# Style stage of a transformer block: GpSimd adds the exponentials of two key chunks, TensorE sums those once per group of heads

## The chip, the cores and the metric

The kernel runs on one core of a Trainium2 chip. That core has TensorE (matrix products, written PE in the rows, with PEld for its weight loads), VectorE (DVE), ScalarE (ACT), GpSimd (POOL) and SyncE (SP), which here only issues transfers. The engines run their own instruction queues, each strictly in order, and wait for one another by semaphores. The metric is the device time of one execution in microseconds (us); less is better.

## What is computed

An 8 x 256 x 512 input goes through an attention layer, a cross attention and an MLP, and then through the style stage, which alone is touched here. In the style stage the 256 rows are channels and the 512 columns are positions, T = 512. With 16 heads of 16 channels:

```python
attn = jnp.einsum('bhqd,bhdk->bhqk', q * scale, k)
attn = jax.nn.softmax(jnp.where(kv_mask[:, :, None, :], attn, -jnp.inf), axis=-1)
mean = jnp.einsum('bhqk,bhkd->bhqd', attn, v)
ex2 = jnp.einsum('bhqk,bhkd->bhqd', attn, v * v)
std = jnp.sqrt(jax.nn.relu(ex2 - mean * mean))
xn = _masked_instance_norm(x, mask)
out = (xn * std + mean) * mask
```

So for each batch and head the softmax weights give a mean and a second moment of the values, and these scale and shift the normalised input.

## The kernel before

The attention and MLP stages come first. The style stage (`style_phase`) follows, with one step per batch b = 0 to 7. A step has 16 values of s, and each s has two half-steps i = 0 and 1. A pair s, i stands for two heads and one chunk of 128 keys; a group of heads hg takes two values of s and has two of its key chunks, i = 0 and 1, in the tile probs.

The order of the work on each engine is written out by hand. In each half-step TensorE runs `rescore_pair` (two products into ps_s with the row maxima already taken off), then `score_pair` for the maxima of the next batch (into ps_a, two halves in turn), then a part of `weigh` for the group finished two values of s before. `weigh` comes in two kinds: the values (is_sum False, into ps_m, first half-step) and the sums (is_sum True, into ps_d, second half-step), which multiply probs by the constant tile place and so add up the exponentials for the denominators. Each kind takes one key chunk i per s, so a group has two passes of sums. Projections of the next batch follow the second half-step: q0 at s = 0, k0 at s = 1, q1 at s = 8, k1 at s = 9, v0 at s = 11, v1 at s = 13.

ScalarE takes the exponentials out of ps_s (`exp_pair`, line 2007) and between them copies, sums squares, takes the logarithm of the denominators (`take_log`, s = 2), issues the transfers of the reciprocals (`write_recips`, s = 4; `place_recips`, s = 5) and takes the root at s = 11. VectorE reduces each score pair to maxima (`maxima`, line 2151) and between these runs recip_count (s = 2), the Newton chain of the reciprocals (newton_in and newton_out at s = 3, keep_recips at s = 4; lines 2184, 2189, 2196), two scales at s = 8 (line 2207), normalise, variance and clip (s = 9 to 11), and the split of the next inputs, xc_lo (line 2113, s = 12 and 15). These late passes in step b belong to batch b-1.

GpSimd in step b: keep_x and instance_stats of batch b-1, round_xc, put_together (xf times work, line 1938; plus mean, line 1941) of batch b-1, square_v of batch b+1, round_xc. SP issues transfers in a fixed order; at the end of step b stand the store of batch b-1, a wait until it has landed, and the load of xf for the next pass (`store`, `load_final`), and then step b+1 with the mask, the rows of q0 and k0 (`write_rows`) and their way back into the stacks (`place_rows`), which the score pair at s = 6 needs. After step 7 the last batch is finished in the tail.

Of the kernel before, what the change touches and what calls it, by code (L numbers as in the profile page):

```python
# [11 lines left out]
P = 128  # L12
# [1552 lines left out]
def style_phase(nc, made, x_in, context, keep, out, minus_lo):  # L1565
# [53 lines left out]
    with ExitStack() as ctx:  # L1619
# [44 lines left out]
        junk = square[:, 0, :]  # L1664
        xf = sb("xf", [P, CT, T])
        work = sb("work", [P, CT, T])
        keep_b8 = sb("keep_b8", [P, T], U8)
# [26 lines left out]
        rescored, exped, weighed = sem("rescored"), sem("exped"), sem("weighed")  # L1694
        values_summed = sem("values_summed")
# [17 lines left out]
        with nc.Block() as block:  # L1713
# [152 lines left out]
            def _(pool):  # L1866
# [68 lines left out]
                def put_together(b):  # L1935
                    pool.wait_ge(x_normed, CT * (b + 1))
                    pool.wait_ge(rooted, b + 1)
                    nc.gpsimd.tensor_tensor(xf[:, :, :], xf[:, :, :], work[:, :, :], ALU.mult
                                            ).then_inc(styled, 1)
                    pool.wait_ge(styled, b + 1)  # L1940
                    nc.gpsimd.tensor_tensor(xf[:, :, :], xf[:, :, :], mean[:, :, :], ALU.add
                                            ).then_inc(finished, 1)

                def step(b, par, first=False, second=False, tail=0):
                    pre = isinstance(b, int) and b < 0
                    if not first:
                        keep_x(b - 1, second)
                        instance_stats(b - 1)
                    if tail < 1:
                        round_xc(b + 2, 0, pre)  # L1950
                    if not first:
                        put_together(b - 1)
                    if tail < 2 and not pre:
                        square_v(b + 1, 1 - par)
                    if tail < 1:
                        round_xc(b + 2, 1, pre)

                step(-1, 1, first=True)
# [6 lines left out]
                step(B - 1, 1, tail=2)  # L1965
                keep_x(B - 1)
                instance_stats(B - 1)
                put_together(B - 1)

            @block.scalar  # L1970
            def _(act):
# [21 lines left out]
                def place_recips(b):  # L1993
# [555 lines left out]
```

## Time and profile before

| what | value |
|---|---|
| median of 3 runs | 1868.33 us (1866.65 to 1869.82) |
| profiled execution | 1860.64 us, span 1858.8 us |
| TensorE busy | 1606.5 us, 86% of the span |
| VectorE busy | 1158.1 us, 62% |
| ScalarE busy | 968.7 us, 52% |
| GpSimd busy | 328.1 us, 18% |

All durations come from the one profiled execution. In a row of the timeline the first number is the start in us from the beginning of the span, the second how long it lasted (of several instructions, from the first to the last), then engine, line and operation, what is written and what is read, and in brackets the idle time before it and what ended that. Products are pipelined, so a busy TensorE is not TensorE at its peak.

### The profile page before, as it was taken

How to read it: one execution, taken by the hardware profiler on the slowest of the kernel's cores; microseconds unless marked ns; L12 is line 12 of the kernel's file. 1: busy time of each engine (PE TensorE's matmuls, PEld its weight loads, DVE VectorE, ACT ScalarE, POOL GpSimd, SP SyncE). 2: the span in 40 equal slices, each digit the busy share in tenths (PEclk: the TensorE clock that was granted, in tenths of full speed). 3: DMA queues.
4: the chain of work that ended last, by engine and by line, in shares of the span. 5: the costliest groups of instructions: out<-in, count | busy, mean ns of one | idle time of the engine just before them, and what ended most of it. 6: DMA issues, size and time to landing. Idle time of an engine off the chain costs nothing. (4 is left out here: it accounts for less than half of the span.)

```text
span 1858.8 us, 32728 instructions
## 1 busy us (share of the span) xinstructions
PE 1606.5 (86%) x11072; PEld 1108.4 (60%) x11072; DVE 1158.1 (62%) x2293; ACT 968.7 (52%) x2061; POOL 328.1 (18%) x339
## 2 busy tenths in 40 slices
PE   5889888878888888778999999957999899899983
PEld 4777777767777777657888888932333333333320
DVE  5777777787877777664222222337787777768741
ACT  3666666665766666662111111104576566566673
POOL 4011111121111111122222222210121312212212
PEclk9999999989999999978999999977999999999996
DMA  6334443454544444522010002263565465556411
GB/s 207 67 99 103 101 99 101 114 144 117 140 117 115 119 119 108 159 103 85 35 35 35 34 34 66 74 137 75 130 167 141 119 166 137 135 135 160 112 44 59
DMA packets 139680, 197.29 MB, mean 106 GB/s; under 512 B 20416, under 2 KB 72264, under 8 KB 139560
## 3 DMA queue, kind: packets, MB, share of 16 engines
q1 hardware_dynamic: 134120, 180.79, 37.3%
q0 software_dynamic: 3104, 10.49, 1.9%
q10 hardware_dynamic: 2336, 4.46, 0.8%
q8 instruction: 70, 1.15, 0.3%
q14 instruction: 50, 0.41, 0.1%
HBM read 93.75 MB, written 42.73 MB: 73 GB/s over the span
## 5 line engine op out<-in xcount | busy, mean ns | idle before, releaser
L2151 DVE TENSOR_REDUCE style_mx<-style_ps_a 128x2 f32<-128x1024 f32 x256 | 308.8, 1221 | 55.8 <-PE style_ps_a L2350 53.7
L2007 ACT ACTIVATE style_probs<-style_ps_s 128x1024 f32<-128x1024 f32 x256 | 261.4, 1021 | 138.2 <-PE style_ps_s L2374 122.0
L455 ACT ACTIVATE attn_sc<-attn_sc,attn_neg_max 128x256 f32<-128x256 f32 x512 | 254.2, 500 | 77.2 <-DVE attn_neg_max L613 75.9
L1178 DVE TENSOR_TENSOR mlp_g_lo<-mlp_g,mlp_g_hi 128x512 fp32r<-128x512 f32 x64 | 51.7, 808 | 273.4 <-POOL mlp_g_hi L1066 273.4
L613 DVE CUSTOM_DVE_ANT_0 attn_sc<-attn_sc,attn_mask_add 128x256 f32<-128x256 f32 x512 | 208.3, 462 | 18.4 <-DVE attn_sc L602 0.2
L465 ACT ACTIVATE attn_probs_t<-attn_ps_t 128x1024 f32<-128x1024 f32 x128 | 130.7, 1021 | 158.3 <-PE attn_ps_t L822 157.9
L1127 ACT ACTIVATE mlp_g<-mlp_ps_h,mlp_b_col 128x256 f32<-128x256 f32 x128 | 53.7, 471 | 299.0 <-PE mlp_ps_h L1244 299.0
L602 DVE TENSOR_TENSOR attn_sc<-attn_ps_s,attn_mask_mul 128x1024 f32<-128x1024 f32 x128 | 155.6, 1216 | 82.7 <-PE attn_ps_s L810 60.0
L2374 PEld LDWEIGHTS style_ps_s<-style_q_stack,style_k_stack 51*128 51x128 f32 x512 | 48.8, 186 | 239.3 <-ACT style_probs L2007 206.5
L2374 PE MATMUL style_ps_s<-style_q_stack,style_k_stack 51*128 51x512 f32 x512 | 130.8, 507 | 38.5 <-ACT style_probs L2007 25.0
L822 PE MATMUL attn_ps_t<-attn_ident,attn_sc 128*128 128x128 f32 x1024 | 138.0, 279 | 19.0 <-ACT attn_probs_t L465 19.0
L1244 PE MATMUL mlp_ps_h<-mlp_y_hi,mlp_w_hi 128*128 128x256 f32 x512 | 146.8, 287 | 0.0
L1244 PE MATMUL mlp_ps_h<-mlp_y_hi,mlp_w_lo 128*128 128x256 f32 x512 | 145.3, 284 | 0.0
L1244 PE MATMUL mlp_ps_h<-mlp_y_lo,mlp_w_hi 128*128 128x256 f32 x512 | 145.1, 283 | 0.0
L2394 PE MATMUL style_ps_m<-style_probs,style_vv 128*32 128x512 f32 x1024 | 138.9, 615 | 0.0
L739 PE MATMUL attn_ps_p<-attn_y_hi,attn_w_hi 128*128 128x256 f32 x384 | 115.1, 300 | 27.5 <-ACT attn_x_ln L434 13.8
L2394 PE MATMUL style_ps_d<-style_probs,style_place 128*32 128x512 f32 x1024 | 138.1, 611 | 0.0
L2350 PE MATMUL style_ps_a<-style_k_stack,style_q_stack 49*128 49x512 f32 x512 | 112.4, 434 | 29.0 <-POOL style_ident L1875 16.6
L822 PEld LDWEIGHTS attn_ps_t<-attn_ident,attn_sc 128*128 128x128 f32 x1024 | 119.0, 144 | 21.0 <-issue 21.0
L739 PE MATMUL attn_ps_p<-attn_y_hi,attn_w_lo 128*128 128x256 f32 x384 | 110.6, 288 | 0.0
L739 PE MATMUL attn_ps_p<-attn_y_lo,attn_w_hi 128*128 128x256 f32 x384 | 110.3, 287 | 0.0
L810 PE MATMUL attn_ps_s<-attn_k_stack,attn_q_stack 96*128 96x256 f32 x512 | 89.2, 297 | 21.7 <-DVE attn_sc L602 21.3
(203 smaller groups left out, 3454.3 us busy)
## 6 DMA issues: line engine op xcount, KB each, us to landing
attn_q_stack<-attn_qk_hi SPq DMA_DIRECT2D x256, 64.0 KB, 2.1
attn_k_stack<-attn_qk_hi SPq DMA_DIRECT2D x240, 64.0 KB, 2.0
style_qk_rows<-style_qk_hi SPq DMA_DIRECT2D x28, 512.0 KB, 2.8
style_q_stack<-style_qk_rows SPq DMA_DIRECT2D x32, 384.0 KB, 6.8
style_k_stack<-style_qk_rows SPq DMA_DIRECT2D x32, 384.0 KB, 9.3
attn_q_stack<-attn_qk_lo SPq DMA_DIRECT2D x128, 64.0 KB, 2.0
x<-attn_x_res SPq DMA_DIRECT2D x16, 512.0 KB, 3.0
attn_k_stack<-attn_qk_lo SPq DMA_DIRECT2D x120, 64.0 KB, 2.0
```

Source lines behind the costliest of these rows:

```text
L455: nc.scalar.activation(sc[:, u % NS, h, t, :], sc[:, u % NS, h, t, :], ACT.Exp, bias=neg_max[:, u % NS, h, t:t + 1], scale=-1.0, accum_out ...
L465: nc.scalar.activation(probs_t[:, grp % 2, 2 * (u % 2):2 * (u % 2) + 2, :, :], ps_t[:, :, :, :], ACT.Copy).then_inc(probs_made, 1)
L602: nc.vector.tensor_tensor(sc[:, s, :, :, :].rearrange("p h t k -> p h (t k)"), ps_s[:, :, :, :].rearrange("p h t k -> p h (t k)"), mask_mu ...
L613: nc.vector.tensor_tensor_reduce(out=sc[:, s, h, t, :], in0=sc[:, s, h, t, :], in1=mask_add[:, t, :], scale=-1.0, scalar=3e38, op0=ALU.add ...
L739: ins = nc.tensor.matmul(out, l_slice(lhs[a], k), r_slice(rhs[w], k), start=(n == 0), stop=(n == 3 * steps - 1))
L822: ins = nc.tensor.transpose(ps_t[:, h, k, t * P:t * P + P], sc[:, u % NS, h, t, k * P:k * P + P], ident[:, :])
L1244: ins = nc.tensor.matmul(ps_h[:, m % 2, i, :], w[c][:, k, col:col + P], a[par][:, k, :], start=(n == 0), stop=(n == 3 * KT - 1))
L2007: nc.scalar.activation(probs[:, hg % 2, 2 * m:2 * m + 2, i, :], ps_s[:, :, :], ACT.Exp, scale=SCALE).then_inc(exped, 1)
L2151: nc.vector.tensor_reduce(mx[:, 2 * (m % 2) + i, m // 2 % 4::4], ps_a[:, half_of(b, key), :, :], axis=AX.X, op=ALU.max).then_inc(turn_read, 1)
L2350: ins = nc.tensor.matmul(ps_a[:, half_of(b, key), e, :], q_stack[64 * e:64 * e + K_SCORE, p, j, t * P:t * P + P], k_stack[64 * e:64 * e + ...
L2374: ins = nc.tensor.matmul(ps_s[:, e, :], k_stack[64 * e:64 * e + K_MAX, par, j, col:col + P], q_stack[64 * e:64 * e + K_MAX, par, j, :], st ...
L2394: ins = nc.tensor.matmul((ps_m, ps_d)[is_sum][2 * D * h:2 * D * h + 2 * D, :], lhs, probs[:, hg % 2, h, i, :], start=(half == 0 and i == 0 ...
```

## The change

GpSimd adds, for each s, the exponentials of the two key chunks (`add_pair`) into a new tile pair_sum, which has one buffer for each of the two values of s of a group. TensorE's sums read pair_sum and run once per group, at odd s only. GpSimd's order is written anew around the additions: addition s-1 stands at place s, addition 15 at s = 0 of the next step; square_v follows at s = 0, keep_x at s = 2, instance_stats at s = 8, round_xc at 10 and 14, put_together at 12 and 15, the second of these after addition 14. An addition waits until its exponentials are there and until the sum of the group before is done. To make room for pair_sum, den, rough, newton and recip_b share tiles with square, work and mean; so the two scales swap their order, the squaring of the mean waits for both, recip_count moves to s = 5, and some waits are added.

```diff
-        den = sb("den", [P, T])
-        rough = sb("rough", [P, T])
-        newton = sb("newton", [P, T])
-        recip_b = sb("recip_b", [P, CT, T])
+        pair_sum = sb("pair_sum", [P, 2, 2, T])
...
+        junk, den = square[:, 0, :], square[:, 1, :]
...
+        rough, newton, recip_b = work[:, 0, :], work[:, 1, :], mean
...
+                def add_pair(b, s, first=False):
+
+                    hg, m = s // 2, s % 2
+                    n_exped = counted_to(pool, PAIRS * b + 2 * s + 2)
+                    n_weighed = counted_to(pool, HG * b + hg)
+                    pool.wait_ge(ident_made, 1)
+                    pool.wait_ge(exped, n_exped)
+                    if not (first and hg == 0):
+                        pool.wait_ge(weighed, n_weighed)
+                    two = probs[:, hg % 2, 2 * m:2 * m + 2, :, :]
+                    nc.gpsimd.tensor_tensor(pair_sum[:, m, :, :], two[:, :, 0, :], two[:, :, 1, :], ALU.add
+                                            ).then_inc(pair_added, 1)
+
                 def step(b, par, first=False, second=False, tail=0):
...
+                    for s in range(STEPS):
+                        if s > 0:
+                            add_pair(b, s - 1, first)
+                        elif not first:
+                            add_pair(b - 1, STEPS - 1)
+                        if s == 0 and not first:
+                            square_v(b, par)
+                        if s == 2 and not first:
+                            keep_x(b - 1, second)
+                        if s == 8 and not first:
+                            instance_stats(b - 1)
+                        if s == 10 and tail < 1:
+                            round_xc(b + 2, 0)
+                        if s == 12 and not first:
+                            put_together(b - 1, 0)
+                        if s == 14 and tail < 1:
+                            round_xc(b + 2, 1)
+                        if s == 15 and not first:
+                            put_together(b - 1, 1)
...
+                add_pair(B - 1, STEPS - 1)
                 keep_x(B - 1)
                 instance_stats(B - 1)
-                put_together(B - 1)
+                for l in range(2):
+                    put_together(B - 1, l)
...
-                def place_recips(b):
+                def place_recips(b, first=False):
 
                     act.wait_ge(recips_written, DMA * (b + 1))
+                    if not first:
+                        act.wait_ge(finished, b)
...
                 def square_mean(b, first=False):
-                    act.wait_ge(scaled, 2 * b + 1)
+                    act.wait_ge(scaled, 2 * b + 2)
...
-                    nc.vector.tensor_tensor((mean, work)[l][:, :, :], (raw_mean, raw_second)[l][:, :, :],
+                    nc.vector.tensor_tensor((work, mean)[l][:, :, :], (raw_second, raw_mean)[l][:, :, :],
                                             recip_b[:, :, :], ALU.mult).then_inc(scaled, 1)
...
-                        if s == 2 and late:
+                        if s == 5 and late:
                             recip_count(b - 1, second)
...
-                    if not is_sum:
+                    if is_sum:
+                        pe.wait_ge(pair_added, STEPS * b + 2 * hg + 2)
+                    else:
                         pe.wait_ge(exped, PAIRS * b + 4 * hg + 3 + i)
...
+                        rhs = pair_sum[:, h // 2, h % 2, :] if is_sum else probs[:, hg % 2, h, i, :]
...
+                            if is_sum and s % 2 == 0:
+                                return
```

## Rows read from the trace of the kernel before

**Rows 1.** Windows view, the style stage (columns in the first line)

```profile
core 0: us, PE busy (x) PEld busy (x) DVE busy (x) ACT busy (x) POOL busy (x), PEclk, DMA share, GB/s
...
1300.00:1858.00 558.00, 487.67 (x3264) 163.65 (x3262) 384.02 (x396) 352.37 (x432) 111.36 (x99) 0.96 0.49 126
```

**Rows 2.** Timeline, exponentials in half-steps with scores, then (step 7) without

```profile
1713.71 1.02 ACT L2007 ACTIVATE style_probs<-style_ps_s 128x1024 f32<-128x1024 f32 x1 [0.64 <-PE style_ps_s L2374]
...
1715.38 1.02 ACT L2007 ACTIVATE style_probs<-style_ps_s 128x1024 f32<-128x1024 f32 x1 [0.64 <-PE style_ps_s L2374]
...
1799.55 1.02 ACT L2007 ACTIVATE style_probs<-style_ps_s 128x1024 f32<-128x1024 f32 x1 [0.60 <-PE style_ps_s L2374]
...
1801.17 1.02 ACT L2007 ACTIVATE style_probs<-style_ps_s 128x1024 f32<-128x1024 f32 x1 [0.60 <-PE style_ps_s L2374]
```

**Rows 3.** Timeline, step 6 at s = 0: the sum, then q0's projection

```profile
1697.94 1.07 PE L2394 MATMUL style_ps_d<-style_probs,style_place 128*32 128x512 f32 x8
...
1698.94 0.50 PE L2317 MATMUL style_ps_a<-style_xc_hi,style_w_hi 128*128 128x512 f32 x1
```

**Rows 4.** Groups by form, GpSimd, 128x1024 (xcount, busy us, mean ns)

```profile
L332 POOL TENSOR_TENSOR attn_x_res<-attn_x_res,attn_bo_row 128x1024 f32<-128x1024 f32 x16 | 38.3, 2391 | 250.4 <-DMA attn_x_res<-x 130.2 <-DMA attn_x_res<-in_x 120.2
...
L1895 POOL TENSOR_TENSOR style_vv<-style_vv 128x1024 f32<-128x1024 f32 x7 | 13.3, 1893 | 46.1 <-DVE style_vv L2137 46.1
```

**Rows 5.** Timeline, GpSimd passes and VectorE beside them; a lone VectorE pass

```profile
1602.70 2.35 POOL L1938 TENSOR_TENSOR style_xf<-style_xf,style_work 128x1024 f32<-128x1024 f32 x1 [9.18 <-ACT style_work L2052]
1602.82 1.23 DVE L2151 TENSOR_REDUCE style_mx<-style_ps_a 128x2 f32<-128x1024 f32 x1
...
1603.96 2.17 DVE L2113 TENSOR_TENSOR style_xc_lo<-style_xc,style_xc_hi 128x1024 fp32r<-128x1024 f32 x1
...
1605.13 3.24 POOL L1941 TENSOR_TENSOR style_xf<-style_xf,style_mean 128x1024 f32<-128x1024 f32 x1
...
1845.49 1.22 DVE L2207 TENSOR_TENSOR style_work<-style_raw_second,style_recip_b 128x1024 f32<-128x1024 f32 x1
```

**Rows 6.** Timeline, sums at s=15 and next s=1, into steps 6, 7

```profile
1694.57 1.07 PE L2394 MATMUL style_ps_d<-style_probs,style_place 128*32 128x512 f32 x8
...
1702.96 1.06 PE L2394 MATMUL style_ps_d<-style_probs,style_place 128*32 128x512 f32 x8
...
1763.56 1.06 PE L2394 MATMUL style_ps_d<-style_probs,style_place 128*32 128x512 f32 x8
...
1770.32 1.06 PE L2394 MATMUL style_ps_d<-style_probs,style_place 128*32 128x512 f32 x8
```

**Rows 7.** Timeline, step 6: k0 rows, Newton passes, score at s=6

```profile
1707.19 0.36 SPq L1736 DMA_DIRECT2D style_qk_rows<-style_qk_hi  x1
...
1711.62 0.68 DVE L2184 TENSOR_TENSOR style_newton<-style_den,style_rough 128x512 f32<-128x512 f32 x1
...
1713.42 0.68 DVE L2189 SCALAR_TENSOR_TENSOR style_newton<-style_newton,style_rough 128x512 f32<-128x512 f32 x1
...
1715.16 0.68 DVE L2196 SCALAR_TENSOR_TENSOR style_newton<-style_newton,style_keep_b 128x512 f32<-128x512 f32 x1
...
1720.63 0.49 PE L2350 MATMUL style_ps_a<-style_k_stack,style_q_stack 49*128 49x512 f32 x2 [0.23 <-DMA style_k_stack<-style_qk_rows]
```

**Rows 8.** Timeline, step 7 and the tail: the store, the load, what follows

```profile
1817.56 0.59 SPq L1806 DMA_DIRECT2D out<-style_xf  x1
...
1820.83 0.41 SPq L1801 DMA_DIRECT2D style_xf<-x  x1
...
1822.58 1.06 PE L2394 MATMUL style_ps_d<-style_probs,style_place 128*32 128x512 f32 x8
...
1845.61 1.06 ACT L2048 ACTIVATE style_square<-style_mean 128x1024 f32<-128x1024 f32 x1 [13.67 <-DVE style_mean L2207]
```

**Rows 9.** Timeline, then windows (columns as rows 1): TensorE after a pause

```profile
1621.37 0.79 PE L2374 MATMUL style_ps_s<-style_q_stack,style_k_stack 51*128 51x512 f32 x2 [2.46 <-issue]
...
1620.00:1630.00 10.00, 8.63 (x30) 3.23 (x30) 2.45 (x2) 2.05 (x2) 2.98 (x2) 0.55 0.22 67
```

More of the change, by code:

```diff
@@ L1694, in style_phase @@
         rescored, exped, weighed = sem("rescored"), sem("exped"), sem("weighed")
+        pair_added = sem("pair_added")
         values_summed = sem("values_summed")
@@ L1933, in instance_stats, with put_together @@
                                             ).then_inc(rstd_made, 1)
[L1935 to L1939, printed above, removed]
+                def put_together(b, l):
+                    if l == 0:
+                        pool.wait_ge(x_normed, CT * (b + 1))
+                        pool.wait_ge(rooted, b + 1)
+                        nc.gpsimd.tensor_tensor(xf[:, :, :], xf[:, :, :], work[:, :, :], ALU.mult
+                                                ).then_inc(styled, 1)
+                        return
                     pool.wait_ge(styled, b + 1)
@@ L1942, in put_together @@
                                             ).then_inc(finished, 1)
-                def step(b, par, first=False, second=False, tail=0):
[L1945 to L1956, printed above, removed]
@@ L1958, in _ @@
-                step(-1, 1, first=True)
+                def add_pair(b, s, first=False):
+                    hg, m = s // 2, s % 2
+                    n_exped = counted_to(pool, PAIRS * b + 2 * s + 2)
+                    n_weighed = counted_to(pool, HG * b + hg)
+                    pool.wait_ge(ident_made, 1)
+                    pool.wait_ge(exped, n_exped)
[4 more added lines that the diff above has]
+                                            ).then_inc(pair_added, 1)
@@ L1959, in _ @@
+                round_xc(1, 0, True)
+                round_xc(1, 1, True)
                 step(0, 0, first=True)
@@ L2024, in take_log @@
                     if not first:
-                        act.wait_ge(refined, b)
+                        act.wait_ge(styled, b)
                     nc.scalar.activation(rough[:, :], den[:, :], ACT.Ln).then_inc(log_made, 1)
@@ L2081, in step @@
                             if s == 5:
-                                place_recips(b - 1)
+                                place_recips(b - 1, second)
                             if s in (4, 6, 7, 8):
@@ L2388, in weigh @@
                             pe.wait_ge(raw_copied, GROUPS * b + g)
-                    if i == 0 and is_sum and hg == 0 and not first:
+                    if is_sum and hg == 0 and not first:
                         pe.wait_ge(den_copied, b)
@@ L2393, in weigh @@
                             vv[:, par, 2 * half + i, 4 * g + h, :, :].rearrange("p d e -> p (d e)"))
[L2394 to L2397 removed]
+                        rhs = pair_sum[:, h // 2, h % 2, :] if is_sum else probs[:, hg % 2, h, i, :]
+                        ins = nc.tensor.matmul((ps_m, ps_d)[is_sum][2 * D * h:2 * D * h + 2 * D, :], lhs, rhs,
+                                               start=(half == 0 and (g == 0 if is_sum else i == 0)),
+                                               stop=(half == 1 and (g == GROUPS - 1 if is_sum else i == 1)))
                     if i == 1 and half == 1 and not is_sum:
                         ins.then_inc(values_summed, 1)
[L2400 removed]
+                    if is_sum:
                         ins.then_inc(weighed, 1)
@@ L2438, in _ @@
                 step(B - 1, 1, "last")
-                for i in range(2):
-                    for is_sum in range(2):
-                        weigh(B - 1, HG - 1, i, is_sum, 1)
+                weigh(B - 1, HG - 1, 0, 0, 1)
+                weigh(B - 1, HG - 1, 1, 0, 1)
+                weigh(B - 1, HG - 1, 1, 1, 1)
         nc.clear_and_free_semaphores(sems)
```

9 lines of the change are left out of this document (2 added, 7 removed).

## Prediction

> **What bounds the kernel now.** I read the table of stretches first. The style stage, about 558 us of the 1858.8 us span, has TensorE busy 487.67 us, VectorE 384.02, ScalarE 352.37 and GpSimd 111.36 at a granted clock of 0.96 [rows 1]. That looks like a stage bound by TensorE, and GpSimd looks free. Shares do not settle it, so I went to the timeline of single half-steps (step b has 16 values of s, each with two half-steps).
>
> In a plain half-step ScalarE's exponential takes 1.02 us, then ScalarE idles 0.64 us for the next rescored pair, which TensorE may only write once the exponential has left ps_s. Exponentials start 1.67 us apart [rows 2]. In the last step from s = 6 on, TensorE has no score pair to make, a good piece of work less per half-step, and the exponentials still start 1.62 us apart [rows 2]. So the plain half-step is a loop of exponential and rescoring, and TensorE work taken out of it returns at most 1.67 - 1.62 = 0.05 us. TensorE is the later one only where a projection follows the sum in the same half-step. At s = 0 the sum starts at 1697.94 and the projection of q0 at 1698.94 [rows 3]: there the sum costs 1.00 us.
>
> **What the removed sums give.** The change drops the sums of every even s and keeps one at every odd s. Of the six half-steps with a projection, only q0 (s = 0) and q1 (s = 8) lose a sum; k0, k1, v0, v1 stand at odd s. Steps 0 to 6 have projections. At most 7 x 2 x 1.00 = 14 us there, and 7 x 6 x 0.05 = 2.1 us from the other even s.
>
> **What the additions cost GpSimd.** 16 passes per batch over 128x1024 fp32 with two inputs. The nearest rows are the 16 additions of the same size at 2391 ns; the one cheaper row is the squaring, 1893 ns, which reads one tile twice; the dearest is 3.24 us [rows 4, 5]. I take 2.39 and a gap of 0.08 (1602.70 + 2.35 to 1605.13 [rows 5]); bounds 1.89 and 3.24. Per batch 16 x 2.47 = 39.5 us beside the 14 us it has now, in steps of about 70 us: it fits on average. The dependences are tighter: pair_sum has one buffer per half, so the additions of a group wait until the sum of the group before is done, and TensorE's queue stands behind each sum.
>
> **The step boundary (s = 15 to s = 1).** Let E be the end of the sum at s = 15, 1694.57 + 1.07 = 1695.64. The last sum of the batch follows at 1702.96 = E + 7.32 [rows 6]; without q0's sum it could start at E + 6.32. In the change GpSimd has three passes in that window: addition 14, the last pass over xf (put_together 1), addition 15. With 0.1 for the wait: 0.1 + 3 x 2.47 = E + 7.51, so the sum starts at about E + 7.53. The gain of q0 is gone and 0.21 is lost, in the five steps 2 to 6: +1.05 us. Steps 0 and 1 have no pass over xf there and keep 1.00 each: -2.0. Step 7 has no q0 and no k0: its window was 1770.32 - (1763.56 + 1.06) = 5.70 [rows 6], so 7.53 costs +1.83. Queued behind that sum are k0's projection and all later rescoring; ScalarE's copy of the denominators waits too. square_v moves behind addition 15 and ends near E + 9.4, before its reader at s = 2.
>
> **VectorE and GpSimd hold each other off.** At 1603.96 VectorE starts xc_lo, which reads two SBUF tensors, while GpSimd multiplies (1602.70 to 1605.05, an undisturbed 2.35). xc_lo ends at 1606.13, 1.08 after that pass; GpSimd's next pass starts at 1605.13 and takes 3.24 in place of 2.35. A lone two-input pass of VectorE takes 1.22 (1845.49). So each waited for the other's whole instruction [rows 5]. The reduce at 1602.82, which reads PSUM, kept its 1.23 beside the same pass [rows 5].
>
> Per step VectorE has three 0.68 us passes of this kind in the Newton chain (s = 3 and 4), two scales at s = 8, the variance at s = 10 and two xc_lo. The Newton chain decides: ScalarE's queue stands at write_recips until it is done, with the next exponentials behind it. Walked with E: newton_in was at E + 15.98 [rows 7]; GpSimd by then does keep_x (moved to s = 2), until about E + 17.5. newton_out meets addition 2, keep_recips meets addition 3. Each waits about 1 us, in all +3.5. If the two only shared the time, each would lose as xc_lo did per its length, (2.17 - 1.22) x 0.68 / 1.22 = 0.5, with recip_count (now after the chain) giving back 0.2: +1.3. No row shows which phases will meet, so I take +2.5, between them, for steps 1 to 7: +17.5 us. Bounds: 0 if none meets, 3 x 2.39 = 7.2 if each waits for a whole pass.
>
> The Trainium skill (SBUF — State Buffer, section "SBUF: two separate sides") calls this port pair an exclusive lock for the whole instruction, and counts a one-input VectorE pass in its two-port mode as well. By that rule the clip at s = 11 could be held too, up to 2.39 us in six steps, 14 us: about 1913 in place of the number below. No row here shows a clip beside a GpSimd pass.
>
> At s = 8 q1's sum is gone, but scale 0 can be held behind addition 7, and the score at s = 9 needs the reduce behind it. I give steps 1 to 6 nothing (bounds -1.00 and +1.2 each) and step 0 its 1.00. For the variance, on the way to the clip and the root, I take 0.5 x 6 = 3 us (bounds 0 and 2.4 each).
>
> **SP's queue.** The store of batch b-1 waits for the last pass over xf, now E + 4.96; the load of xf waits for the store (1817.56 to 1820.83, 3.3 us [rows 8]), and the mask, q0's and k0's rows stand behind. k0's rows left at 1707.19 = E + 11.55, and the k stack came 0.23 us late already [rows 7]. I estimate that k0's rows leave 1.5 to 2 us later; that lies beside the Newton delay, which ends at the same s = 6, so it costs nothing extra while that delay is there, and up to 1.5 x 5 = 7.5 us if it is not.
>
> **The tail.** Here one chain ends the kernel. The store of batch 6 stood at 1817.56, then the load at 1820.83, and behind it in ScalarE's and GpSimd's queues the moments and everything to the end [rows 8]. In the change that store waits for addition 14 and the pass over xf, which wait for the sum at s = 15 of the last step, 1822.58 + 1.06 = 1823.64 [rows 8]: + 0.1 + 2 x 2.47 = 1828.6. The chain starts 11.1 us later. Also the squaring of the mean began at 1845.61, 1.1 before the second scale ended (1845.49 + 1.22) [rows 5, 8]; with the scales swapped it waits for both: +1.1. Together +12.2 us, with nothing beside it to hide it. Addition 15 and the last sum end near 1832, inside that delay. Other edits (aliases, den, rough, recip_b, the waits on styled and finished) wait for things a step old: 0.
>
> **The sum.** -2.0 + 1.05 + 1.83 (boundary) - 1.0 (q1) - 2.1 + 17.5 + 3 + 12.2 = +30.5 us. The profiled execution took 1860.64 us (span 1858.8), so it would become 1891. It lies 7.7 us under the median 1868.33; on the median the forecast is 1899 us.
>
> **Rivals.**
> A, the removed sums come through. If VectorE and GpSimd rarely meet and additions cost 1.89, the boundary sum starts at E + 6.5: -2.0 - 0.83 x 5 + 0.8; q1 gives -7, the rest -2.1; the tail 11.7. Sum -2.7: 1865.6, and some us less if TensorE's hidden share in plain half-steps is over 0.05. It decides from a Newton delay under 0.2 us with SP's delay hidden. For it: GpSimd has room on average. Against: the 3.24 us row, and the tail, which no phase changes.
> B, TensorE's clock. After a pause of 2.46 us before 1621.37 the clock of the next 10 us was 0.55 [rows 9]. The walk leaves TensorE idle for 2 to 3 us at s = 5, behind write_recips. At 0.55 the 8.63 busy us would be 4.75 at full clock: up to 3.9 per step, 7 x 3.9 = 27: 1926.
> C, GpSimd bounds the loop. At 3.24 two additions and a sum take 2 x 3.32 + 1.06 + 0.2 = 7.9 against four half-steps, 6.7: +1.2 for some three windows a step, 25 us, and 2.5 x 6 at the boundary: about 1939.
> That the change does not do what it says would show as 16 sums per batch; its code leaves no room for that.
>
> **How the numbers follow.** Forecast (slower, terms as above, 1878 to 1915) 0.70; A 0.13; B 0.13; C 0.04. A run of this kernel can tell about 0.2% (3.7 us) from no change. A splits into 0.04 faster, 0.08 same and 0.01 slower; so slower 0.88. The range 1872 to 1930 takes in the forecast with its bounds and B, and leaves out A and C.
>
> **What would show it.** Sums halve to 512 and plain exponentials stay 1.6 us apart. TensorE waits for pair_added at s = 1, near 1.2 us. newton passes last over 0.68, some over 1.5, and write_recips comes 1 to 3.5 us later against s = 4. The store of batch 6 comes about 5 us after the sum at s = 15 of the last step, and the end some 11 us later than now after that sum. I am wrong if Newton passes stay at 0.68, if additions run under 2 us, if the clock falls in each step, or if plain half-steps shorten.

## The result: slower by 3%, and the profile after

| | before | after |
|---|---|---|
| median of four runs each | 1867.49 us | 1922.07 us |
| span of the profiled execution | 1858.8 us | 1920.2 us |
| TensorE, VectorE, GpSimd busy | 1606.5, 1158.1, 328.1 us | 1583.6, 1225.4, 640.1 us |

The ratio is 1.0303 (95% interval 1.0282 to 1.0324). The forecast was 1899 us in a range of 1872 to 1930: sign and range held, but it had +30.5 us where +54.6 came. The 1922 lies above the 1878 to 1915 that the prediction gave to its own account, and near the 1926 of rival B. What follows is mostly about the missing 24 us. (The median of before is that of the three runs shown above and a fourth, 1859.93.)

The page of the kernel after, the busy times and the group of the additions:

```profile
PE 1583.6 (82%) x10560; PEld 1105.3 (58%) x10560; DVE 1225.4 (64%) x2293; ACT 970.6 (51%) x2061; POOL 640.1 (33%) x467
...
L1957 POOL TENSOR_TENSOR style_pair_sum<-style_probs 128x1024 f32<-128x1024 f32 x128 | 313.2, 2466 | 211.0 <-PE style_ps_d L2425 176.0
```

An addition takes 2466 ns, near the 2391 of [rows 4], and GpSimd stood idle 211.0 us ahead of its additions: it had room. The table of stretches, over the style stage and then in 20 us of step 4 around s = 11, columns as in [rows 1]:

```profile
1300.00:1919.00 619.00, 470.05 (x2806) 161.12 (x2806) 452.02 (x400) 356.63 (x436) 412.84 (x223) 0.88 0.45 113
...
1620.00:1630.00 10.00, 6.34 (x38) 2.47 (x34) 8.65 (x8) 4.88 (x6) 6.90 (x6) 0.87 0.84 248
1630.00:1640.00 10.00, 8.84 (x52) 3.22 (x44) 7.77 (x7) 6.70 (x6) 5.43 (x3) 0.79 0.82 119
```

Against [rows 1] TensorE was busy 17.6 us less, VectorE 68.0 us more with nearly the same instructions (400 against 396), and the mean clock fell from 0.96 to 0.88. VectorE's groups of the style stage show which of its passes became longer:

```profile
L2179 DVE TENSOR_REDUCE style_mx<-style_ps_a 128x2 f32<-128x1024 f32 x230 | 276.9, 1219 | 51.0 <-PE style_ps_a L2378 50.4
L2251 DVE TENSOR_SCALAR style_xf<-style_xf,style_small 128x512 f32<-128x512 f32 x12 | 22.1, 1878 | 0.0
L2190 DVE TENSOR_SCALAR style_mx<-style_mx 128x64 f32<-128x64 f32 x15 | 15.8, 1055 | 1.3
L2217 DVE SCALAR_TENSOR_TENSOR style_work<-style_work 128x512 f32<-128x512 f32 x7 | 14.7, 2107 | 0.0
L2224 DVE SCALAR_TENSOR_TENSOR style_work<-style_work,style_keep_b 128x512 f32<-128x512 f32 x7 | 12.0, 1709 | 0.0
L2212 DVE TENSOR_TENSOR style_work<-style_square,style_work 128x512 f32<-128x512 f32 x7 | 10.1, 1450 | 0.0
L2263 DVE TENSOR_SCALAR style_work<-style_work 128x1024 f32<-128x1024 f32 x6 | 4.1, 677 | 0.0
```

Behind the first bar of a row stand the busy time in us and the mean of one pass in ns. The Newton passes (L2212, L2217, L2224) went from 682 each to 1450, 2107 and 1709, as foreseen. Two more were held that the prediction had not counted: normalise (L2251) and the doubling of the row maxima (L2190, only 64 elements in each partition). The reduce, which reads PSUM, and the clip (L2263) were not longer than before; in steps 1 to 6 no clip met a GpSimd pass.

The timeline of the kernel after: in step 4 the Newton chain, the doubling at s = 6, normalise and the doubling at s = 14, then the boundary from step 5 to 6, and the tail:

```profile
1588.83 2.38 POOL L1911 TENSOR_TENSOR style_xf<-style_xf,style_keep_b 128x1024 f32<-128x1024 f32 x1
...
1590.07 1.69 DVE L2212 TENSOR_TENSOR style_work<-style_square,style_work 128x512 f32<-128x512 f32 x1
...
1592.17 5.14 POOL L1957 TENSOR_TENSOR style_pair_sum<-style_probs 128x1024 f32<-128x1024 f32 x2 [0.97 <-PE style_ps_d L2425]
...
1592.81 2.29 DVE L2217 SCALAR_TENSOR_TENSOR style_work<-style_work 128x512 f32<-128x512 f32 x1
...
1596.16 1.70 DVE L2224 SCALAR_TENSOR_TENSOR style_work<-style_work,style_keep_b 128x512 f32<-128x512 f32 x1
...
1598.67 0.63 ACT L2068 ACTIVATE style_square<-style_xf 128x512 f32<-128x512 f32 x1 [3.51 <-DVE style_work L2224]
...
1602.98 0.20 DVE L2190 TENSOR_SCALAR style_mx<-style_mx 128x64 f32<-128x64 f32 x1
...
1621.33 4.72 POOL L1957 TENSOR_TENSOR style_pair_sum<-style_probs 128x1024 f32<-128x1024 f32 x2
...
1623.71 3.79 DVE L2251 TENSOR_SCALAR style_xf<-style_xf,style_small 128x512 f32<-128x512 f32 x2
...
1626.13 1.10 POOL L1888 TENSOR_SCALAR style_xc_hi<-style_xc 128x1024 fp32r<-128x1024 f32 x1
...
1628.69 0.79 PE L2378 MATMUL style_ps_a<-style_k_stack,style_q_stack 49*128 49x512 f32 x2 [2.59 <-DVE style_mx L2179]
...
1632.12 1.03 ACT L2035 ACTIVATE style_probs<-style_ps_s 128x1024 f32<-128x1024 f32 x1 [4.71 <-PE style_ps_s L2402]
...
1643.27 4.70 POOL L1957 TENSOR_TENSOR style_pair_sum<-style_probs 128x1024 f32<-128x1024 f32 x2 [0.64 <-PE style_ps_d L2425]
...
1643.90 1.80 DVE L2190 TENSOR_SCALAR style_mx<-style_mx 128x64 f32<-128x64 f32 x1
...
1730.32 1.06 PE L2425 MATMUL style_ps_d<-style_pair_sum,style_place 128*32 128x512 f32 x8
...
1738.70 1.07 PE L2425 MATMUL style_ps_d<-style_pair_sum,style_place 128*32 128x512 f32 x8 [0.90 <-POOL style_pair_sum L1957]
...
1872.00 1.07 PE L2425 MATMUL style_ps_d<-style_pair_sum,style_place 128*32 128x512 f32 x8
...
1877.95 0.41 SPq L1806 DMA_DIRECT2D out<-style_xf  x1
```

Newton_in met keep_x, the other two met the additions, and ScalarE stood 3.51 us. Then, at 1623.71, normalise began: its first pass met addition 9 (the second of the two that began at 1621.33) and took 2.61 us, its second met round_xc (1626.13) and took 1.26, together 3.79. The score reduces stand behind them in VectorE's queue, TensorE's next score waited 2.59 us for one, its two products then took 0.79 us where the two before that wait took 0.50, and ScalarE stood 4.71 us before its next exponential, where a plain half-step has 0.64 [rows 2]. The doubling of the maxima ran free at s = 6 (0.20 us; addition 4 began only behind it, at 1603.64) and was held at s = 14, where it began 0.63 us behind addition 12.

The account by places, from the starts of the exponentials (differences of first starts at each s, added over steps 1 to 6; tail from the start of the last exponential to the end of the span), in us. The columns after the second are kernels of the experiments below:

| s | before | after | order_only | early_all | early_no4 | early_no1 | early_no14 | early_no124 | group_4 |
|---|---|---|---|---|---|---|---|---|---|
| 0 | 35.7 | 24.6 | 35.8 | 24.6 | 24.6 | 24.6 | 28.4 | 27.3 | 35.1 |
| 1 | 33.1 | 37.5 | 33.1 | 33.0 | 33.0 | 33.0 | 32.9 | 33.0 | 32.9 |
| 2, 3 | 42.3 | 43.3 | 42.3 | 46.7 | 45.7 | 47.8 | 43.3 | 45.5 | 42.3 |
| 4, 5 | 51.1 | 69.1 | 50.2 | 57.3 | 61.5 | 44.0 | 48.5 | 46.3 | 50.9 |
| 6, 7 | 43.6 | 47.9 | 43.7 | 49.4 | 49.8 | 64.2 | 53.7 | 43.6 | 42.3 |
| 8 | 34.3 | 28.3 | 34.3 | 28.3 | 28.3 | 29.7 | 28.3 | 28.3 | 34.3 |
| 9, 10 | 50.9 | 53.5 | 50.9 | 53.4 | 53.5 | 53.0 | 53.4 | 55.2 | 50.9 |
| 11 | 37.9 | 60.9 | 37.9 | 63.1 | 37.9 | 64.0 | 37.9 | 37.9 | 59.4 |
| 12 to 14 | 73.5 | 81.1 | 73.6 | 83.6 | 77.0 | 81.1 | 79.7 | 77.3 | 74.7 |
| 15 | 26.5 | 20.5 | 27.5 | 20.5 | 20.5 | 20.5 | 29.4 | 27.8 | 29.5 |
| tail | 36.1 | 48.1 | 37.3 | 40.6 | 40.2 | 40.6 | 40.9 | 41.3 | 37.7 |

After less before, by places: s = 0 and 15, -17.1; s = 8, -6.0; s = 1 to 3, +5.4; s = 4 to 7, +22.3; s = 9 to 14, +33.2; the tail, +12.0; what lies ahead of the first exponential, step 0 and step 7, not in the table, +11.7 (4.7, 1.8 and 5.2). Together +61.5, against 61.4 between the two spans; the medians differ by 54.6. The 4.7 ahead of the first exponential need not be the change's: with and without additions, the first exponential starts anywhere from 1269.8 (before) to 1277.3 us (early_store, group_7).

### The profile page after: what moved, and what is told of

The parts are those of the page before. It is cut to its first block and busy times, and to the rows that moved or that the text cites. A ratio compares the mean times of both kernels' runs of the same rounds, so it can differ in the third digit from the quotient of the medians.

```text
span 1920.2 us, 32101 instructions
## 1 busy us (share of the span) xinstructions
PE 1583.6 (82%) x10560; PEld 1105.3 (58%) x10560; DVE 1225.4 (64%) x2293; ACT 970.6 (51%) x2061; POOL 640.1 (33%) x467
## 5 line engine op out<-in xcount | busy, mean ns | idle before, releaser
L1957 POOL TENSOR_TENSOR style_pair_sum<-style_probs 128x1024 f32<-128x1024 f32 x128 | 313.2, 2466 | 211.0 <-PE style_ps_d L2425 176.0
L2179 DVE TENSOR_REDUCE style_mx<-style_ps_a 128x2 f32<-128x1024 f32 x256 | 307.3, 1218 | 53.7 <-PE style_ps_a L2378 52.8
L2402 PE MATMUL style_ps_s<-style_q_stack,style_k_stack 51*128 51x512 f32 x512 | 136.3, 529 | 76.1 <-ACT style_probs L2035 72.3
L2378 PE MATMUL style_ps_a<-style_k_stack,style_q_stack 49*128 49x512 f32 x512 | 119.2, 461 | 50.6 <-DVE style_mx L2179 30.1
L2425 PE MATMUL style_ps_m<-style_probs,style_vv 128*32 128x512 f32 x1024 | 149.8, 661 | 0.2 <-issue 0.2
L739 PE MATMUL attn_ps_p<-attn_y_hi,attn_w_hi 128*128 128x256 f32 x384 | 116.0, 302 | 27.4 <-ACT attn_x_ln L434 13.1
L1066 POOL TENSOR_SCALAR mlp_g_hi<-mlp_g 128x512 fp32r<-128x512 f32 x64 | 41.6, 650 | 264.0 <-ACT mlp_g L1127 210.3
L332 POOL TENSOR_TENSOR attn_x_res<-attn_x_res,attn_bo_row 128x1024 f32<-128x1024 f32 x16 | 38.0, 2373 | 253.2 <-DMA attn_x_res<-x 132.0
```

The source lines that it names most:

```text
L739: ins = nc.tensor.matmul(out, l_slice(lhs[a], k), r_slice(rhs[w], k), start=(n == 0), stop=(n == 3 * steps - 1))
L1957: nc.gpsimd.tensor_tensor(pair_sum[:, m, :, :], two[:, :, 0, :], two[:, :, 1, :], ALU.add).then_inc(pair_added, 1)
L2179: nc.vector.tensor_reduce(mx[:, 2 * (m % 2) + i, m // 2 % 4::4], ps_a[:, half_of(b, key), :, :], axis=AX.X, op=ALU.max).then_inc(turn_read, 1)
L2402: ins = nc.tensor.matmul(ps_s[:, e, :], k_stack[64 * e:64 * e + K_MAX, par, j, col:col + P], q_stack[64 * e:64 * e + K_MAX, par, j, :], st ...
L2425: ins = nc.tensor.matmul((ps_m, ps_d)[is_sum][2 * D * h:2 * D * h + 2 * D, :], lhs, rhs, start=(half == 0 and (g == 0 if is_sum else i == 0)),
```

## The experiments

The theory of the prediction (H) is that VectorE and GpSimd hold each other off. Its rivals here are the new order with its shared tiles (O), GpSimd's own queue, which makes others wait whatever its passes touch (Q), and TensorE's clock. Within H the question was which of the held passes cost the time. The kernel before was run beside each, and ratios are to it.

**order_only.** All of the change but the additions: no GpSimd pass over probs, two passes of sums.

```diff
+    ADDED = ()
...
                     hg, m = s // 2, s % 2
+                    if hg not in ADDED:
+                        return
...
-                    if is_sum:
+                    one = is_sum and hg in ADDED
+                    if one:
```

> GpSimd adds nothing and TensorE sums both key chunks as before; the new order of GpSimd, the shared tiles, the swapped scales and the new waits stay. Theory H (GpSimd's additions hold VectorE's SBUF passes, and the store of batch 6 waits behind two additions): nothing is left to hold, the last pass over xf runs as soon as the root is there, so the time is that of before plus 1.1 for the swapped scales, 1866 to 1874. Rival O (the new order and the shared tiles are what costs): 1900 or more. Newton passes at 0.68 and normalise at 0.54 by H.

1868.26 us (8 runs), ratio 1.0009 (0.9993 to 1.0025). VectorE's groups of the style stage in this kernel:

```profile
L2255 DVE TENSOR_SCALAR style_xf<-style_xf,style_small 128x512 f32<-128x512 f32 x14 | 7.0, 542 | 6.9 <-POOL style_small L1935 6.9
...
L2228 DVE SCALAR_TENSOR_TENSOR style_work<-style_work,style_keep_b 128x512 f32<-128x512 f32 x7 | 4.8, 682 | 0.0
...
L2194 DVE TENSOR_SCALAR style_mx<-style_mx 128x64 f32<-128x64 f32 x15 | 2.9, 196 | 1.3
```

The new order and the shared tiles cost nothing in the steps; the tail is 1.2 us longer, where 1.1 was forecast for the swapped scales. These three rows are the undisturbed lengths. So O did not come: all of the loss comes with the additions and the single pass of sums.

**blank_pass.** Each addition is replaced by two constant fills of pair_sum on the same waits, which read no SBUF; together they take some 1.9 us (0.96 each), a little less than an addition. The denominators are then constants.

```diff
-                    nc.gpsimd.tensor_tensor(pair_sum[:, m, :, :], two[:, :, 0, :], two[:, :, 1, :], ALU.add
+                    nc.gpsimd.memset(pair_sum[:, m, :, :], 2.0).then_inc(pair_blank, 1)
...
+                    nc.gpsimd.memset(pair_sum[:, m, :, :], 2.0).then_inc(pair_added, 1)
```

> Each addition is replaced by two constant fills of the same tile, the second after the first, some 2.1 to 2.4 us together, which read no SBUF; the sums are so of constants and the output is wrong for that. Waits, order and the number of sums are those of the changed kernel. Theory H: VectorE's two-input passes are no longer held (0.68 and 1.22), s = 4 and s = 11 shrink by 3 to 4 us each per step; the gain of the removed sums (14) and the tail (10 to 12) remain: 1860 to 1875. Rival Q (GpSimd's queue is simply too slow for its place, the sums wait for it): as the changed kernel, 1915 to 1925.

1895.0 us (2 runs), ratio 1.0145 (1.0112 to 1.0179): between the two, so a miss for H as it stood (1860 to 1875) and for Q (1915 to 1925). VectorE's and GpSimd's groups show why:

```profile
L2256 DVE TENSOR_SCALAR style_xf<-style_xf,style_small 128x512 f32<-128x512 f32 x14 | 12.7, 948 | 9.7 <-POOL style_small L1933 9.7
L2195 DVE TENSOR_SCALAR style_mx<-style_mx 128x64 f32<-128x64 f32 x15 | 12.6, 843 | 1.3
...
L2240 DVE TENSOR_TENSOR style_work<-style_raw_second,style_mean 128x1024 f32<-128x1024 f32 x7 | 8.5, 1215 | 0.3 <-DVE style_max_row L2206 0.3
...
L2229 DVE SCALAR_TENSOR_TENSOR style_work<-style_work,style_keep_b 128x512 f32<-128x512 f32 x7 | 4.8, 680 | 0.0
...
L1963 POOL MEMSET style_pair_sum<- 128x1024 f32 x122 | 117.1, 960 | 13.1
```

Passes with two SBUF inputs (the scale, 1215 ns against 2087 in the kernel after; keep_recips, 680 against 1709) run free beside a fill: in steps 1 to 7 keep_recips began inside a fill each time. Passes with one SBUF input (normalise 948 against 542, the doubling 843 against 196) are held by a fill as well; a doubling that began some 0.08 us behind a fill ended just behind it, after 0.91 to 0.93. So there are two kinds of hold, and the Newton passes and normalise are of different kinds. TensorE's waits in the same kernel show a term that the Newton delay had covered:

```profile
PE style_ps_a L2383 <- DMA style_k_stack<-style_qk_rows: 15.7, 7, 3.4
```

With the Newton chain nearly free (newton_in 0.83 to 0.94 us beside keep_x), the score at s = 6 waited 2.1 to 3.4 us for k0's rows in each of steps 2 to 6. In SP's queue these stand behind the later store; with the pass over xf at s = 12, and so an earlier store, in the early_ kernels below the same wait came to 1.7 us once and to at most 1.0 else.

**groups_3_7.** Only head groups 3 and 7, whose sums stand beside the projections q1 and q0, are added by GpSimd; the second pass over xf stands at s = 13.

```diff
+    ADDED = (3, 7)
...
-                        if s == 15 and not first:
+                        if s == 13 and not first:
```

> Only the groups of heads 3 and 7 are added by GpSimd (4 additions per batch in place of 16); these are the groups whose even sum stands before the projections of q1 and q0. The others keep two passes of sums. The second pass over xf stands at s = 13 in every step. If the gain is 1.00 us at s = 0 and at s = 8 of the steps with projections (14 us) and H is right, almost no VectorE pass is held: 1852 to 1862 (ratio 0.992 to 0.997). If the removed sums give nothing there: 1866 to 1872. If one addition at s = 7 costs what scale 0 is held by: up to 1868.

1861.13 us (10 runs), ratio 0.9966 (0.9951 to 0.998): faster than before by 0.3%, inside the expected 1852 to 1862. The 1.0 us of q0 and of q1 come through in each step (s = 8 took 28.3 in place of 34.3 us). But s = 9 took 8.07 and 7.67 us in steps 2 and 5 in place of 5.0. The timeline of step 2:

```profile
1440.25 4.98 POOL L1961 TENSOR_TENSOR style_pair_sum<-style_probs 128x1024 f32<-128x1024 f32 x2 [22.20 <-PE style_ps_d L2430]
...
1442.87 3.44 DVE L2239 TENSOR_TENSOR style_work<-style_raw_second,style_mean 128x1024 f32<-128x1024 f32 x1
...
1447.50 0.50 PE L2382 MATMUL style_ps_a<-style_k_stack,style_q_stack 49*128 49x512 f32 x2 [2.09 <-DVE style_mx L2183]
```

Additions 6 and 7 end at 1440.25 + 4.98 = 1445.23, so with some 2.4 us each the second had just begun when the scale came, and the scale took 3.44 us: the addition and then its own 1.22.

**early_store.** In the last step alone the second pass over xf moves to s = 13, to free the tail.

```diff
-                        if s == 15 and not first:
+                        if s == (13 if tail == 2 else 15) and not first:
```

> The changed kernel, but in the last step alone the second pass over xf of batch 6 stands at s = 13, ahead of additions 13 and 14. Theory of the tail: the store of batch 6 leaves 8 to 11 us earlier against the sum at s = 15, and the end with it: 1911 to 1914. If the tail hangs on something else (the last sum, the reciprocals): 1920 to 1923.

1920.07 us (2 runs), ratio 1.028 (1.025 to 1.0309): a miss. The timeline at the end of the last step:

```profile
1872.27 2.36 POOL L1957 TENSOR_TENSOR style_pair_sum<-style_probs 128x1024 f32<-128x1024 f32 x1 [5.02 <-PE style_ps_d L2425]
1874.59 2.35 POOL L1944 TENSOR_TENSOR style_xf<-style_xf,style_mean 128x1024 f32<-128x1024 f32 x1
1876.90 2.35 POOL L1957 TENSOR_TENSOR style_pair_sum<-style_probs 128x1024 f32<-128x1024 f32 x1
1876.97 0.41 SPq L1806 DMA_DIRECT2D out<-style_xf  x1
```

At s = 13 the pass stands behind addition 12, and addition 12 waits for a sum (5.02 us). The tail fell by 6.1 us (48.1 to 42.0), but step 7, where the additions behind the pass came later, took 4.4 of them back (67.1 in place of 62.7). The place has to be ahead of addition 12.

**early_all.** The second pass over xf right behind the first, at s = 12, in every step. This is the base of the next four.

```diff
-                        if s == 15 and not first:
+                        if s == 12 and not first:
```

> The changed kernel with one move: in every step the second GpSimd pass over xf stands right behind the first, at s = 12, in place of s = 15, so that the batch is stored earlier and the boundary to the next step is free of it. If the tail's 12 us were the store that stands behind sum (15, 1) (4.88 us after it in the changed kernel) and the 0.9 us per step at s = 1 were GpSimd coming late out of that pass: tail 39 to 42 us in place of 49.7, s = 1 back to 5.5 us, 1904 to 1910 us in all. If both only move to the additions of s = 13 to 15, which then start later: 1916 to 1923.

1907.81 us (2 runs), ratio 1.024 (1.0207 to 1.0274). The tail fell from 48.1 to 40.6 us (counted from one exponential earlier, as the expectation does, from 49.7 to 42.2) and s = 1 from 37.5 to 33.0, as before the change. That settles both terms: the store behind the last sum, and GpSimd late at the boundary. At s = 2 to 5 it gained 8.4 us more, at s = 12 to 14 it lost 2.5.

**early_no4, early_no1, early_no14, early_no124.** From early_all, one to three head groups go back to two passes of sums, with no addition: group 4 (additions 8, 9, beside normalise), group 1 (2, 3, beside Newton), both, and both with group 2 (4, 5, beside the doubling at s = 6).

```diff
+    ADDED = (0, 1, 2, 3, 5, 6, 7)
```

> As early_all, but the additions of head group 4 (8 and 9, those that run beside the normalise of VectorE) are left out and the group is summed by TensorE in two passes as before. If the 3.5 to 4.1 us per step at s = 11 come from the normalise that GpSimd's additions hold (1878 ns in place of 540): normalise back to about 540 ns, s = 11 to about 6.3 us, 20 to 24 us less than early_all, less some 1 us per step for the pass of sums that comes back: 14 to 24 us less. If they come from the scores' order or the swapped scales: no more than 5 us between the two.

1882.94 us (2 runs), ratio 1.0107 (1.0045 to 1.0169): 24.9 us less than early_all, a little over the top of the 14 to 24 expected. The two runs lie 17 us apart (1874.36 and 1891.53), so the saving is known only as 15 to 35 us; the stretches of the profiled run are sharper. Normalise fell from 1682 to 540 ns, s = 11 from 63.1 to 37.9 us, the value before, in all six steps.

> As early_all, but the additions of head group 1 (2 and 3, those beside the Newton passes) are left out and the group is summed in two passes. If the 3.3 us per step at s = 4 are the Newton chain held by additions: newton_in and newton_out back to 680 to 900 ns, s = 4 down by 2.5 to 3.3 us per step, 15 to 22 us less than early_all. If TensorE's clock after its pauses carries the loss rather than the chain, s = 4 falls by less than 1.5 us per step: under 10 us less.

1912.03 us (2 runs), ratio 1.0263 (1.0227 to 1.0299): a miss, no gain. The Newton chain was free (newton_out 825 ns, keep_recips 680) and s = 4 and 5 fell from 57.3 to 44.0 us, less than before the change. But s = 6 and 7 rose from 49.4 to 64.2: another wait took the first one's place.

> As early_all, but the additions of both groups (1 and 4) are left out, so that neither the Newton passes nor the normalise meet them. If the two holds add up: early_no1's and early_no4's savings summed, 1860 to 1878 us, and no stretch of 10 us inside a step with a granted clock under 0.9, besides a pause of TensorE at the loop's jump. If the two are one loss (a clock that falls anyway once either pause is there), the sum falls short by more than 8 us or goes beyond it by as much.

1886.26 us (4 runs), ratio 1.0131 (1.0103 to 1.016): outside 1860 to 1878, and stretches at a clock of 0.83 stayed inside the steps. The two measured differences to early_all, -24.9 and +4.2, do add up (1887.2), as far as the two runs of early_no4 tell; what missed is that early_no1 alone saves nothing. TensorE's waits, and below them one row of VectorE's groups, name the other wait:

```profile
PE style_ps_a L2393 <- DVE style_mx L2194: 13.1, 8, 2.2
```

```profile
L2194 DVE TENSOR_SCALAR style_mx<-style_mx 128x64 f32<-128x64 f32 x15 | 26.6, 1770 | 1.3
```

The doubling of the maxima, 196 ns alone, took 1770 in the mean, and 2.19 to 2.30 us beside addition 4 at s = 6 of steps 1 to 6. Here the doubling began 0.1 to 0.2 us behind addition 4. In the kernel after, with the Newton chain held, it began some 0.7 us ahead of addition 4 in each of these steps and took 0.20 (the mean of 1055 ns there comes from s = 14). In early_all it met addition 4 in steps 2 and 4 alone, took 2.2, and s = 6 took 7.31 and 5.87 us against 3.74 to 4.34 in the others. So the one delay kept the other away.

> As early_no14, but the additions of head group 2 (4 and 5) are left out as well; GpSimd adds groups 0, 3, 5, 6 and 7. In early_no14 the doubling of the maxima at s = 6 (64 elements, 195 ns before) took 1770 ns in the mean beside addition 4, and TensorE waited 13.1 us in 8 pauses for it. If that hold is what was left of the loss at s = 6: doubling mostly back to about 195 ns at s = 6, s = 6 down from 4.4 to 7.1 us to 3.3, 12 to 20 us less than early_no14: 1866 to 1874, which is 1.002 to 1.006 of the kernel before. If s = 6 is late for another reason (the DMAs of k_stack behind SP's queue): s = 6 stays over 4.4 us and the time at 1880 or more.

1867.33 us (10 runs), inside the 1866 to 1874 expected; its ratio, 1.0011 (0.9992 to 1.0031), lies a little under the expected 1.002 to 1.006. s = 6 and 7 are back at 43.6 us and TensorE's wait for the doubling is gone. With the earlier store, leaving out three groups of eight undoes the loss; what the five others still give at s = 0 and 8 goes into the tail (41.3) and into s = 9 to 14.

**group_4.** The counterpart: only group 4 is added, everything else in two passes (and the second pass over xf at s = 13, as in groups_3_7).

```diff
+    ADDED = (4,)
```

> Only head group 4 (additions 8 and 9, which run while VectorE normalises) is added by GpSimd, the seven others in two passes: one part of the change alone, the counterpart of early_no4. If this group by itself costs what early_no4 gave back: normalise up from 541 ns to 1.8 to 1.9 us, s = 11 up from 6.3 to 9.7 to 11.7 us in each of steps 1 to 6, 20 to 28 us over order_only, 1.010 to 1.015 of the kernel before. If the hold costs only where the rest of the step is late as well: under 8 us, under 1.005.

1888.57 us (4 runs), ratio 1.0131 (1.0097 to 1.0164), 20 us over order_only by the medians and 22.7 by the ratios (0.0122 x 1863.73). s = 11 took 9.31 to 10.52 us in steps 1 to 6 (9.7 to 11.7 was expected), in place of 6.32; their sum is 59.4 against 37.9. VectorE's group, and the timeline of one normalise:

```profile
L2255 DVE TENSOR_SCALAR style_xf<-style_xf,style_small 128x512 f32<-128x512 f32 x14 | 24.4, 1785 | 6.2 <-POOL style_small L1935 6.2
```

```profile
1607.56 4.72 POOL L1961 TENSOR_TENSOR style_pair_sum<-style_probs 128x1024 f32<-128x1024 f32 x2
...
1610.08 3.67 DVE L2255 TENSOR_SCALAR style_xf<-style_xf,style_small 128x512 f32<-128x512 f32 x2
...
1614.93 0.79 PE L2382 MATMUL style_ps_a<-style_k_stack,style_q_stack 49*128 49x512 f32 x2 [2.47 <-DVE style_mx L2183]
...
1618.35 1.02 ACT L2039 ACTIVATE style_probs<-style_ps_s 128x1024 f32<-128x1024 f32 x1 [4.58 <-PE style_ps_s L2406]
```

With all other additions away, it is the same picture as in the kernel after. One head group in eight makes the loss at s = 11.

**groups_3_7_w.** groups_3_7, with addition 7 made to wait for the scale.

```diff
+                    if s == 7 and not first:
+                        n_scaled = counted_to(pool, 2 * b - 1)
...
+                    if s == 7 and not first:
+                        pool.wait_ge(ident_made, 2)
+                        pool.wait_ge(scaled, n_scaled)
```

> As groups_3_7, but addition 7 first waits for the scale of the second moments on VectorE (which took 3.44 us in place of 1.22 in steps 2 and 5, where addition 7 had begun 0.3 us ahead of it, and s = 9 took 8.07 and 7.67 us there in place of 5.0). If that meeting makes the slow s = 9: the scale at 1.2 us in each step, s = 9 at 5.0 us in all of steps 1 to 6, 5 to 6 us less in the profiled run: 0.993 to 0.996 of the kernel before. If the slow s = 9 has another cause: still two steps with s = 9 over 7 us and 0.996 to 0.998.

1857.05 us (6 runs), ratio 0.9957 (0.9941 to 0.9973): the lowest of all, but by the ratios only 1.7 us under groups_3_7, and their intervals overlap. The timeline of step 2:

```profile
1441.89 1.22 DVE L2244 TENSOR_TENSOR style_work<-style_raw_second,style_mean 128x1024 f32<-128x1024 f32 x1
...
1443.28 2.39 POOL L1966 TENSOR_TENSOR style_pair_sum<-style_probs 128x1024 f32<-128x1024 f32 x1 [1.52 <-ACT style_probs L2044]
```

Here the scale ends first, and s = 9 lies between 5.01 and 5.59 us in all of steps 1 to 6: the two slow ones are gone. In steps 1, 4 and 6 the scale still met addition 6 (1.64 to 1.82 us), and s = 9 took 5.35 to 5.59 there.

**group_7.** Only group 7, at the boundary; else as groups_3_7.

```diff
+    ADDED = (7,)
```

> Only head group 7 (additions 14 and 15, at the boundary of two steps) is added by GpSimd, everything else in two passes, the second pass over xf at s = 13. If the 1.0 us per step at s = 0 is a gain by itself: seven times 1.0, 0.995 to 0.997 of the kernel before, s = 8 at 5.7 us as before. If the gain at s = 0 is given back within the step: 0.999 to 1.001.

1865.77 us (12 runs), ratio 1.0005 (0.9993 to 1.0018): a miss. s = 0 took 27.4 us in place of the 35.8 of order_only, 1.0 in each of the six steps (2.4 more fell away with a pause treated below, and s = 15 took 1.6 of that back), so the gain is there. The tail gives 3.1 back (40.4 against 37.3 in order_only), since TensorE's last sum waits 3.2 us for addition 15. The rest of the missing gain was not found.

## Why the prediction was right in sign and short by 24 us

**The tail: right.** +12.2 was forecast, and it measured +12.0. The store came 4.88 us after the end of the last step's sum at s = 15 (1877.95 less 1872.00 + 1.07), where 5.0 was worked out; before it stood ahead of that sum [rows 8]. early_all took 7.5 of the 12 back with the store; 1.2 are the swapped scales (order_only), and TensorE's last sum waiting for addition 15 makes 3.1 (group_7); together they come near the 12.

**The boundary and the removed sums: right for q0, wrong for q1.** In steps 2 to 6 the last sum was to start at E + 7.53; in step 6 it started at 1738.70, which is E + 7.32 (E = 1730.32 + 1.06). s = 0 gained 1.0 us and s = 1 lost 0.7 in the mean. For q1 I gave steps 1 to 6 nothing; s = 8 gained 6.0 us in them. The scale was held there (2087 ns), and s = 9 and 10 paid 2.6 for it at most. Steps 0 and 7, outside the table, went +1.8 and +5.2 us, where the terms came to about -2 and +4.

**The Newton chain: the mechanism right, the size low.** I took 2.5 us per step, between two rules, for want of a row. The three passes measured 5.27 us against 2.04: +3.2, near the +3.5 that the walk with whole instructions gave. s = 4 and 5 took 18.0 us more in six steps, where 15 were forecast. What I had not seen is that this delay stood in the way of two others: k0's rows (1.5 to 2 us in my estimate, hidden; blank_pass showed 2.1 to 3.4 uncovered, where the kernel after waited 1.8 us once) and, at s = 6, the hold of the doubling, which it kept from meeting addition 4. So taking the Newton hold away alone gave nothing.

**The step that failed: "for the variance ... I take 0.5 x 6 = 3 us (bounds 0 and 2.4 each)".** I looked for passes with two SBUF inputs between s = 8 and 11 and found the variance; it ran at 1.21 us, unheld. Normalise, right ahead of it in VectorE's queue with one SBUF input, was held: its first pass by a whole addition, and the second, thus late, by round_xc, 1878 ns in the mean in place of 542. s = 11 cost 23.0 us in place of 3; early_no4 takes it back and group_4 alone makes it. That term is 20 us too small, most of the missing 24 (31 by the spans). It isn't the only miss: others of several us on both sides (below) cancel in part, and that they left about this one is luck.

The Trainium skill (SBUF — State Buffer, section "SBUF: two separate sides") states that a one-input pass of VectorE in its two-port mode needs the shared port against any GpSimd instruction, and a two-input one only against a GpSimd instruction that reads SBUF. blank_pass agrees on both halves (948 and 843 ns, 1215 and 680 ns). I had drawn on this rule, but only for the clip, which met no addition in steps 1 to 6 and stayed at 677 ns. Asked of every one-input pass in the queue, it would have named normalise and the doubling.

**Rivals.** A did not come. Nor did C: over the style stage GpSimd's additions waited 169.1 us for TensorE's sums, and TensorE's sums 11.2 us for additions, some 0.8 at a boundary (0.90 at 1738.70) and 5.5 in the tail. Of Q what came is GpSimd late at s = 1 (4.4 us) and the store in the tail, both terms of the forecast, and early_all gave them back. B came in part, and by my own list that counts against the forecast: the clock fell inside the steps, to 0.79 behind s = 11 in step 4. A held VectorE pass makes TensorE pause, and its next products run longer, as they did behind a pause before the change [rows 9]. In group_4 TensorE waited 14.9 us in 7 pauses for the reduce, 2.1 each, and the step lost 3.6; the other 1.5 falls in the stretch with the lower clock. The two were not measured apart.

**What I did not count.** Before, TensorE paused at the jump of its loop twice (1477.31, 3.06 us, and 1621.37, 2.46 us [rows 9]); the kernel after has no such pause, and s = 15 and 0 gained 11 us beyond the 6 of q0, all of it at these two places. Without that piece of luck the forecast would have been short by some 35. At s = 12 to 14 the kernel after lost 7.6 us, of which 4.3 are the doubling at s = 14: s = 14 took 4.84 to 4.91 us in the five steps where the doubling was held (1.79 to 2.37 us) and 3.94 in step 2, where it ran free, against 3.96 to 4.05 before. The rest falls mostly at s = 13, 1.5 each in steps 1 and 2, and was not taken apart. Whether a doubling is held hangs on when it falls due: early_no4 has 77.0 at s = 12 to 14 against 83.6 in early_all, with the doubling held at full length in one step in place of four.

## What to carry to other kernels

Before GpSimd gets a new stream of passes, write down every VectorE pass that touches SBUF only, one-input ones and tiny ones too, and ask what stands behind it in VectorE's queue: a pass of 0.2 us took 2.3, and the price was paid by the engine that waited for the next reduce. Where several such waits stand in a row, undoing one may show nothing (early_no1); undo them together, and do one alone as the counterpart. Move only the part of the work that stands on the limiting chain: two head groups of eight gave all that the removed sums gave, and three others made most of the loss in the steps.

## What the runs showed that was not expected

One-input and two-input VectorE passes are held by different GpSimd passes: fills held the first (542 to 948 ns), not the second (682 to 680).

TensorE's pause at the jump of its loop goes with the number of sums in the loop's body, and so with the body's length. In the eight profiles with one pass of sums in at most six of the eight head groups there are two such pauses, of 2.46 to 5.04 us; in the six with seven or eight groups, and so the shorter body, there is none. No run changed the length alone, so that it is the cause is not shown. With the low clock behind them they cost some 11 us, nearly as much as the 12 us that the removed sums gave at s = 0 and 8. A kernel with the short body and none of the three bad groups was not tried.
